# A layered matrix chain on eight cores: contiguous first tensors, other orders of the first and last products, later mask joins, wide sums

## The diff under test

The first weights of the query and key and the first x lie contiguously in HBM, one tensor for each piece that is loaded. The first block of M runs through its three kinds of product one half of the contraction at a time, and the later M groups claim their banks one after the other. The first query product waits for the high cut of M alone before its first products. GpSimd joins the masks only when VectorE has added all masks to the bias, and VectorE makes the last bias one step earlier. The sums over the partitions are two products with 512 columns and a square of ones; VectorE picks the diagonal of each 128 columns with the identity, reduces it and inverts it. In the last stage the products of the output and the adds go by head first and row tile second, and one square root and one reciprocal serve both row tiles. There are two warm-up products fewer.

```diff
-    wq_t = dram("wq_t", [P, T, d])
-    wk_t = dram("wk_t", [CP, P, 2, T, d])
+    wq_t = dram("wq_t", [T, P, d])
+    wk_first = dram("wk_first", [T, P, d])
+    wk_second = dram("wk_second", [P, T, d])
+    wk_t = dram("wk_t", [CP - 1, P, 2, T, d])
...
-    x_t = dram("x_t", [PAIRS, P, T * 2 * R])
+    x_first = dram("x_first", [T, P, 2 * R])
+    x_t = dram("x_t", [PAIRS - 1, P, T * 2 * R])
...
-    den_hi, den_lo, ones_r = sb("den_hi", [P, 2, R], F32R), sb("den_lo", [P, 2, R], F32R), sb("ones_r", [P, 2], F32R)
-    ident, ones = sb("ident", [P, P]), sb("ones", [P, 2])
+    den_hi, den_lo, ones_r = sb("den_hi", [P, 2, R], F32R), sb("den_lo", [P, 2, R], F32R), sb("ones_r", [P, P], F32R)
+    den_diag, denom = sb("den_diag", [P, 2 * ST, P]), sb("denom", [P, 2 * ST])
+    ident, ones = sb("ident", [P, P]), sb("ones", [P, P])
...
-    WARM_UPS = 10
+    WARM_UPS = 8
...
-        return 2 * LAST + 2 * s + h
+        return 2 * LAST + 2 * h + s
...
-            sp.dma_start(wk_raw[c][:, blocks, es], wk_t[c, :, blocks, es]).then_inc(wk_in[piece], 16)
+            if piece < T:
+                rows = wk_first[piece]
+            elif c == 0:
+                rows = wk_second
+            else:
+                rows = wk_t[c - 1]
+            sp.dma_start(wk_raw[c][:, blocks, es], rows).then_inc(wk_in[piece], 16)
...
-            for _ in range(WARM_UPS // 5):
+            for _ in range(WARM_UPS // 4):
...
+
+        def m_product(c, blocks, out, a, b, e, t, **kw):
+            return pe.matmul(out.rearrange("p (k e) -> p k e", k=2)[:, blocks],
+                             (wq_hi, wq_lo)[a][:, e, t * P:(t + 1) * P], (wk_hi, wk_lo)[b][c % 2][:, blocks, e, :], **kw)
+
+        def stage_first_m(k):
+
+            blocks = slice(k, k + 1)
+            for e in range(T):
+                landed = T + 1 if k else e + 1
+                for a, b in ((0, 0), (1, 0), (0, 1)):
+                    pe.wait_ge((wq_hi_ready, wq_lo_ready)[a], e + 1)
+                    pe.wait_ge((wk_hi_ready, wk_lo_ready)[b], landed)
+                    for t in range(T):
+                        done = m_product(0, blocks, first_m(k)[:, t, :], a, b, e, t,
+                                         start=a == b == e == 0, stop=b == 1 and e == T - 1)
+            done.then_inc(second_filled if k else filled, 1)
...
             f = fill("m", c)
-            claim(f, 1)
-            for blocks in (slice(0, 1), slice(1, 2)) if c == 0 else (slice(0, 2),):
...
-                for e in range(T):
-                    pe.wait_ge(wq_hi_ready, e + 1)
-                    pe.wait_ge(wk_hi_ready, landed(e))
-                    for t in range(T):
-                        product(t, 0, 0, e, start=e == 0, stop=False)
-                for e in range(T):
-                    pe.wait_ge(wq_lo_ready, e + 1)
-                    for t in range(T):
-                        product(t, 1, 0, e, start=False, stop=False)
-                for e in range(T):
-                    pe.wait_ge(wk_lo_ready, landed(e))
-                    for t in range(T):
-                        done = product(t, 0, 1, e, start=False, stop=e == T - 1)
-                if blocks == slice(1, 2):
-                    done.then_inc(second_filled, 1)
-                else:
-                    done.then_inc(filled, 1)
+            claim(f, 0)
+            for at, t in enumerate(halves_of(f)):
+                if at:
+                    claim(f, 1)
+                for a, b in ((0, 0), (1, 0), (0, 1)):
+                    pe.wait_ge((wk_hi_ready, wk_lo_ready)[b], c + T + 1)
+                    for e in range(T):
+                        done = m_product(c, slice(0, 2), half_of(f, t), a, b, e, t,
+                                         start=a == b == e == 0, stop=b == 1 and e == T - 1)
+            done.then_inc(filled, 1)
 
         def stage_first_q_high():
 
             f = fill("q", 0, 0)
-            pe.wait_ge(evicted, fill("m", 0) + 1)
+            pe.wait_ge(block_hi_ready, 1)
             for e in range(T):
                 pe.wait_ge(first_xt_hi, e + 1)
-                for t in halves_of(f):
-                    for a in range(2):
+                for a in range(2):
+                    if a > e:
+                        pe.wait_ge(evicted, fill("m", 0) + 1)
...
-                    pe.wait_ge(rdenom_ready, p if p == LAST else p - 1)
+                    pe.wait_ge(diag_ready, p if p == LAST else p - 1)
...
         def sum_probs(p):
@@ -533,12 +539,10 @@
             pe.wait_ge(maxes_ready, min(2 * p + 4, H - 2))
             if p == LAST:
                 pe.wait_ge(last_shifted, 2 * CP)
-            for h in range(2):
-                for s in range(ST):
-                    at = 2 * (ST * h + s)
-                    for den in (den_hi, den_lo):
-                        done = pe.matmul(ps_m[:, at:at + 2], den[:, h, s * P:(s + 1) * P], ones_r[:, :],
-                                         start=den is den_hi, stop=den is den_lo)
+
+            for den in (den_hi, den_lo):
+                done = pe.matmul(ps_m[:, :], ones_r[:, :], den[:, :, :].rearrange("p h r -> p (h r)"),
+                                 start=den is den_hi, stop=den is den_lo)
...
             pe.wait_ge(evicted, fill("z", ITEMS - 1, 1) + 1)
             pe.wait_ge(o_hi_ready, LAST + 1)
-            for s in range(ST):
-                for h in range(2):
+            for h in range(2):
+                for s in range(ST):
                     for b in range(2):
                         last_y_product(s, h, 0, 0, b, start=b == 0, stop=False)
-            pe.wait_ge(o_lo_ready, LAST + 1)
+                if h == 0:
+                    pe.wait_ge(o_lo_ready, LAST + 1)
+                    for s in range(ST):
+                        last_y_product(s, h, 0, 1, 0, start=False, stop=False)
+            pe.wait_ge(o_hi_ready, LAST + 2)
             for s in range(ST):
-                for h in range(2):
-                    last_y_product(s, h, 0, 1, 0, start=False, stop=False)
-            pe.wait_ge(o_hi_ready, LAST + 2)
-            for h in range(2):
                 for b in range(2):
-                    last_y_product(0, h, 1, 0, b, start=False, stop=False)
+                    last_y_product(s, 0, 1, 0, b, start=False, stop=False)
             pe.wait_ge(o_lo_ready, LAST + 2)
-            for h in range(2):
-                last_y_product(0, h, 1, 1, 0, start=False, stop=True).then_inc(y_ps, 1)
-            for h in range(2):
+            for s in range(ST):
+                last_y_product(s, 0, 1, 1, 0, start=False, stop=True).then_inc(y_ps, 1)
+            for s in range(ST):
+                last_y_product(s, 1, 0, 1, 0, start=False, stop=False)
                 for b in range(2):
-                    last_y_product(1, h, 1, 0, b, start=False, stop=False)
-                last_y_product(1, h, 1, 1, 0, start=False, stop=True).then_inc(y_ps, 1)
+                    last_y_product(s, 1, 1, 0, b, start=False, stop=False)
+                last_y_product(s, 1, 1, 1, 0, start=False, stop=True).then_inc(y_ps, 1)
...
-        stage_m(0)
+        stage_first_m(0)
+        stage_first_m(1)
         stage_first_q_high()
...
-        for s in range(ST):
-            act.wait_ge(moments_ready, s + 1)
-            act.activation(std[:, s:s + 1], moments[:, s, 1:2], ACT.Sqrt, bias=eps[:, :]).then_inc(std_ready, 1)
+        act.wait_ge(moments_ready, ST)
+        act.activation(std[:, :], moments[:, :, 1], ACT.Sqrt, bias=eps[:, :]).then_inc(std_ready, 1)
...
+        pool.wait_ge(bias_ready, CP)
         for c in range(CP):
             join_masks(c)
...
-        def invert_sums(p):
+        def pick_sums(p):
             dve.wait_ge(denom_ps, p + 1)
             if p:
-                dve.wait_ge(weight_ready, p)
-            dve.reciprocal(rdenom[:, :, :].rearrange("p h s -> p (h s)"),
-                           ps_m[:, 0:4 * ST].rearrange("p (s o) -> p s o", o=2)[:, :, 0]).then_inc(rdenom_ready, 1)
+                dve.wait_ge(rdenom_ready, p)
+
+            dve.tensor_tensor(den_diag[:, :, :], ps_m[:, :].rearrange("p (s q) -> p s q", q=P),
+                              ident[:, :].unsqueeze(1).to_broadcast([P, 2 * ST, P]), ALU.mult).then_inc(diag_ready, 1)
+
+        def invert_sums(p):
+            dve.wait_ge(diag_ready, p + 1)
+            dve.tensor_reduce(denom[:, :], den_diag[:, :, :], AX.X, ALU.add).then_inc(denom_ready, 1)
+            dve.wait_ge(denom_ready, p + 1)
+            dve.reciprocal(rdenom[:, :, :].rearrange("p h s -> p (h s)"), denom[:, :]).then_inc(rdenom_ready, 1)
 
...
-            dve.wait_ge(y_added, 2 * ST * LAST + (2 * s + 1 if h else 0))
+            dve.wait_ge(y_added, 2 * ST * LAST + (s + 1 if h else 0))
...
         def normalise():
+            for h in range(2):
+                for s in range(ST):
+                    add_last(s, h)
             for s in range(ST):
-                for h in range(2):
-                    add_last(s, h)
```

(48 more changed lines are left out.)

## The program it belongs to

```python
q, k, v = ((x @ W).reshape(h, n, d) for W in (Wq, Wk, Wv))    # n 2048, d 256, h 8
a = einsum('hnd,hmd->hnm', q, k) * d ** -0.5 + adj + adj
mask = adj == 0.0
a = softmax(where(mask, -1e6, a), axis=-1)
a = where(mask, 0.0, a)
out = einsum('hnm,hmd->hnd', a, v).transpose(1, 0, 2).reshape(n, h * d)
return layernorm(x + out @ Wout, axis=-1)
```

## Where the time went without the edit

| | |
|---|---|
| time, median of 3 runs | 399.57 us (399.45 to 400.42) |
| profiled execution, own time | 398.65 us |
| its span on the slowest core | 397.0 us (all cores 395.3 to 397.0) |
| granted TensorE clock, share of full | 0.995 to 0.997 |
| TensorE (PE) busy | 387.2 us, 98% of the span |
| weight loads (PEld) busy | 320.9 us, 81% |
| VectorE (DVE) busy | 261.6 us, 66% |
| ScalarE (ACT) busy | 167.2 us, 42% |
| GpSimd (POOL) busy | 188.8 us, 48% |
| chain that ended last | PE 94%, DMA 2%, DVE 2%, issue 1% |

### Its profile

One profiled execution on the slowest core, in us unless ns is written; L12 is line 12 of the kernel. 1 busy time (PEld: TensorE's weight loads), 2 busy tenths in 40 slices (PEclk: granted clock), 3 DMA queues, 4 the chain that ended last, 5 costly groups with the idle time before them and its releaser, 6 DMA issues.

```text
span 397.0 us, 5795 instructions; the slowest of 8 cores (395.3 to 397.0 us)
## 1 busy us (share of the span) xinstructions
PE 387.2 (98%) x1784; PEld 320.9 (81%) x1784; DVE 261.6 (66%) x304; ACT 167.2 (42%) x201; POOL 188.8 (48%) x115
## 2 busy tenths in 40 slices
PE   7999999999999999999999999999999999999993
PEld 7777888888888888888888888888888888888883
DVE  2778977789657485664647296753737486889634
ACT  3642432364433427244251726416160714576521
POOL 0378842459544518355361807538080722258310
PEclk9999999999999999999999999999999999999997
DMA  6992000010000001201000001201000000100000
GB/s 183 319 317 83 2 0 2 0 53 2 1 2 0 0 2 54 81 1 28 0 0 2 0 0 57 75 6 26 2 0 0 2 1 2 26 2 26 0 2 26
DMA packets 5212, 13.73 MB, mean 35 GB/s; under 512 B 576, under 2 KB 1344, under 8 KB 5184
## 3 DMA queue, kind: packets, MB, share of 16 engines
q1 hardware_dynamic: 4896, 13.11, 10.4%
q10 hardware_dynamic: 288, 0.26, 0.3%
HBM read 13.11 MB, written 0.26 MB: 34 GB/s over the span
## 4 chain that ended last, share of the span: by engine, by line
PE 94%; DMA 2%; DVE 2%; issue 1%; SPq 0%; ACT 0%; DVEq 0%; ACTq 0%
PE ps_ring L426 22%; PE ps_o L455 22%; PE ps_ring L400 21%; PE ps_ring L378 14%; PE ps_ring L390 7%; PE ps_o L545 2%; PE ps_ring L330 2%; DMA staging<-x_t 2%; PE ps_misc L540 1%; PE ps_ring L545 1%; PE ps_ring L359 1%; PE ps_misc L518 0%; PE ps_misc L511 0%; DVE acc L1224 0%; DVE logits L1111 0%
## 5 line engine op out<-in xcount | busy, mean ns | idle before, releaser
L979 POOL TENSOR_TENSOR logits<-logits,maxes 128x1024 f32<-128x1024 f32 x23 | 54.9, 2402 | 86.5 <-DVE keymax L1125 55.4
L794 ACT ACTIVATE z_hi<-ps_ring 128x1024 fp32r<-128x1024 f32 (+1 forms) x35 | 29.1, 853 | 104.8 <-PE ps_ring L426 104.8
L1095 DVE TENSOR_TENSOR qk_lo<-ps_ring,qk_hi 128x1024 fp32r<-128x1024 f32 (+1 forms) x34 | 34.6, 1033 | 50.4 <-ACT qk_hi L751 50.4
L1162 DVE TENSOR_TENSOR z_lo<-ps_ring,z_hi 128x1024 fp32r<-128x1024 f32 (+1 forms) x35 | 34.7, 1007 | 23.5 <-ACT z_hi L794 23.5
L1111 DVE TENSOR_TENSOR logits<-ps_ring,bias 128x1024 f32<-128x1024 f32 (+1 forms) x39 | 39.5, 1027 | 12.6 <-PE ps_ring L400 11.6
L751 ACT ACTIVATE qk_hi<-ps_ring 128x1024 fp32r<-128x1024 f32 (+1 forms) x34 | 28.9, 870 | 37.4 <-PE ps_ring L390 37.4
L1154 DVE TENSOR_TENSOR p_lo<-logits,p_hi 128x1024 fp32r<-128x1024 f32 x32 | 41.1, 1308 | 3.4 <-ACT logits L784 3.3
L426 PE MATMUL ps_ring<-p_hi,xa_hi 128*128 128x512 f32 x128 | 39.9, 393 | 0.0
L426 PE MATMUL ps_ring<-p_hi,xa_lo 128*128 128x512 f32 x128 | 39.5, 390 | 0.0
L1125 DVE TENSOR_TENSOR keymax<-keymax,logits 128x512 f32<-128x512 f32 x48 | 35.3, 735 | 6.4 <-DVE logits L1111 3.8
L779 ACT ACTIVATE p_hi<-logits 128x1024 fp32r<-128x1024 f32 x32 | 33.8, 1056 | 11.3 <-DVE logits L1149 7.1
(11 more groups left out here) (177 smaller groups left out, 719.2 us busy)
## 6 DMA issues: line engine op xcount, KB each, us to landing
bias<-adj_t SPq DMA_DIRECT2D x4, 512.0 KB, 12.5
wo_raw<-wout SPq DMA_DIRECT2D x8, 256.0 KB, 3.0
logits<-wv SPq DMA_DIRECT2D x4, 512.0 KB, 11.5
staging<-x_n SPq DMA_DIRECT2D x4, 512.0 KB, 3.6
logits<-wk_t SPq DMA_DIRECT2D x3, 512.0 KB, 9.3
staging<-x_t SPq DMA_DIRECT2D x3, 512.0 KB, 3.5
staging<-x_t SPq DMA_DIRECT2D x2, 256.0 KB, 6.6
wo_raw<-wq_t ACTq DMA_DIRECT2D x2, 128.0 KB, 5.8
```

Of the source, the lines that this page charges most:

```text
L979: pool.tensor_tensor(tile, tile, maxes[h][:, :].unsqueeze(1).to_broadcast([P, WIDE // R, R]), ALU.subtract).then_inc(shifted, 1)
L1095: done = dve.tensor_tensor(lo, ps[:, banks, :].rearrange("p t (h r) -> p t h r", h=2), hi, ALU.subtract)
L1162: done = dve.tensor_tensor(lo, ps[:, banks, :].rearrange("p t (k r) -> p t k r", k=2), hi, ALU.subtract)
```

## A guess before measuring

TensorE was taken to bound the kernel, with 94% of the chain of waits. Head 1.9, sums 2.0 and tail 0.5 us gave 4.4 us, so 395.2 us was expected, range 393.6 to 397.6 us.

## Measured

The kernel now needs 0.98% less time.

The kernel after the change took 396.59 us (median of 5 runs), the one before, beside it, 400.29 us; the ratio is 0.9902, with a 95% interval of 0.9883 to 0.992. The prediction was 395.2 us, 4.4 us faster; measured are 3.7 us by the medians and 3.9 us by the ratio, inside the range of 393.6 to 397.6 us. Some executions on each chip had cores at a lower granted clock for a hundred microseconds and more; the ratios and the medians of times leave such executions out. A span called one at full clock is that of a core whose mean granted clock was 0.994 or more, from whichever execution.

The account below looks back on a forecast made before the run.

Parts of the forecast that it names:

- banks claimed one by one: Early gaps: claiming M's banks half by half removes 0.25 us at 17.19 us and about as much at the next two M products: 0.6 us.
- Head: TensorE's early gaps, before the sums: four savings together 2.1 us, of which 1.9 us were counted.
- mask joins later: Bias product at 34.92 us, slow while GpSimd joins masks; joining later should remove TensorE's 0.6 us loss at 38.47 us.
- The start within it: First query product waiting for the cuts, gain put at 0.7 us; contiguous first tensors may give 0.2 us.
- M by halves and the wait for the high cut alone: First query product loses about 0.45 us waiting for the cuts; with these two changes the gain was put at 0.7 us.
- contiguous tensors: Start of the kernel: contiguous first tensors may give 0.2 us.
- Sums: Four pairs: two wide products replace eight narrow ones on TensorE, 0.5 us each, 2.0 us; VectorE's added work off the path.
- Tail: Behind TensorE's last product: alternating row tiles, one square root and a first add two products sooner give 0.5 us.
- The way to a slower kernel: Wide VectorE work delays a cut TensorE needs by about 1.5 us in four pairs: 6 us lost, 401.2 us; slower: chance 0.04.

## Afterwards

### Why the prediction was right, and where a term was off

The kernel became faster by 3.9 us (ratio 0.9902), and the main cause is that TensorE's stream got shorter. TensorE carries 94% of the chain of waits before the change, so most of what closes a gap or shortens a product in it comes back as time. At full clock the whole change took the median core's span from 396.3 to 392.2 us. Put in alone, the new orders of the head (products of M by halves, banks claimed one by one, masks joined later) gave 1.8 us of it, the largest part, the earlier first tensors 0.7 us, the wide sums 1.0 us and the last stage 0.7 us. These are spans of cores at full clock, taken on two chips, on which the kernel before had 396.2 and 396.3 us; only the head as a whole (ratio 0.9966, 0.9948 to 0.9983) and the last stage (0.997, 0.9954 to 0.9985) are also clear as times. By the starts of the same steps the whole change gave 1.7 us up to the first z product, 1.2 us (core by core) from there to the end of the last sums, and 0.9 us behind them. That the predicted 4.4 us and the measured 3.9 us lie so near is in part luck: the earlier start of the head and the sums together were put 1.3 us too high and the last stage 0.4 us too low, and a lower clock that the prediction did not foresee took 1.8 us on one chip from the new kernel and, as far as is known, from the old one too.

- **Head, predicted 1.9 us (banks claimed one by one 0.6, mask joins later 0.6, an earlier start): right in size at full clock, 1.7 us.** From the first query product to the first logits product the time fell from 17.2 to 16.6 us, which fits the 0.6 us put on the three bank claims. From there to the logits of the second item it fell from 11.6 to 10.9 us, where 0.6 us was put on the mask joins. With everything of the head but the loads put in, the bias product took 1.21 us instead of 2.31 us and the gap of 0.83 us before the second item's query product was gone; with the loads alone both stayed. In the rows of the kernel before, joins of GpSimd run beside the slow product, and in those after none do; the joins were not moved by themselves. The Trainium skill, page "SBUF — State Buffer", section "Who interferes with whom", says that a VectorE instruction with two SBUF inputs contends with a GpSimd instruction that reads SBUF. The trace agrees: 2.31 us beside the joins, 1.21 us without them. The later joins are no clean win: on one core at full clock the bias product fell beside another GpSimd cut and took 3.42 us, maxima beside the moved work took 4.56 us instead of 2.39 us, and TensorE lost 2.3 us, which set the time of that execution (396.62 us, where the median was 394.6 us).
- **The start within it, predicted 0.9 us (0.7 for M by halves and the wait for the high cut alone, 0.2 for contiguous tensors): too high.** The first product of M started 1.2 us earlier at full clock, but the first query product only 0.4 us. In between TensorE waits for the weights of the second block of M, 0.7 and 0.9 us on the two cores whose rows were read and from nothing to 2.5 us on others. Contiguous tensors did not bring that piece earlier: by medians over the cores, its load landed at 7.8 and 8.0 us in two executions of the new kernel, at 7.3 us in the profiled one of the old, and at 7.1 to 8.0 us in the other executions with either layout. With the orders alone the interval from the first product of M to the first query product fell from 3.8 to 3.4 us, with the whole change it grew to 4.6 us. So the prediction followed the cuts and took the landing for granted, and the 2.5 us of loads and orders put in alone are more than the 1.7 us that the head gave within the whole.
- **The clock, not foreseen.** On the first chip all cores of the new kernel ran about 15 us, from 17 us on, at a granted clock of 0.81; its profiled span fell by 2.0 us only, and its first logits product came 0.4 us later than before. The price is 8 products fewer in that stretch than at full clock, 1.8 us. With the head alone put in, on a second chip, each span of the die that had been at full clock showed it, and that die gained nothing, while the die that already had it with the old kernel gained 1.2 us and with it the kernel 1.4 us. The time still fell on that chip because the slower die sets it, and that die paid for the stretch before the change as well. That the old kernel paid for it on the first chip too is likely (it took 400.3 us there, and its one profiled execution 398.65 us) but not shown. What brings the stretch on, the earlier start or the closed gaps, is not shown either. With the wide sums alone put in, the mean clock of that slower die was 0.980 instead of 0.985, and the kernel gained nothing as a time (ratio 1.0004, 0.9987 to 1.0022).
- **Sums, predicted 2.0 us, measured 1.0 us by spans and 1.2 us by starts: the mis-sized term.** The eight narrow products were put at about 1.0 us with their first load, and set against two bare wide products of 0.46 us. The interval from the last product before the sums to the first one behind them is 1.04 us before and 0.69 us after, since a leading slot of 0.23 us belongs to both. That is 0.35 us for each of four pairs, 1.4 us. And VectorE's added work was not all off the path: with the last pair but one the weights are now made behind more of its work, and on the core read TensorE waits 0.2 us twice, at 339 us for a cut of GpSimd and at 347 us for one of VectorE, which the kernel before doesn't. That stretch, from the third sums to the fourth, took 58.9 us before and 59.3 us after, on every core. Counted from the end of each sums to the end of the next, the last pair gained nothing (59.7 us before, 59.8 us after), and the two before it 0.47 us each.
- **Tail, predicted 0.5 us, measured 0.9 us: too small.** From the first last add to the end of the last scaling the time fell from 5.0 to 4.1 us, and the first add came 0.15 us sooner behind the last sums, where the prediction counted two products of 0.12 us. A dependent add followed its predecessor at about 0.6 us, an independent one at 0.4 us (four in 1.66 us); the estimate counted the shared square root but too little for that. The end of the span came 2.1 us behind the last scaling before and 2.25 us after, so 0.9 us of the 1.05 us reached the time. With the last stage alone put in, VectorE's rows take the same times.
- **The way to a slower kernel, VectorE delaying TensorE by 1.5 us in each pair**, did not happen: at full clock the loss is 0.4 us, in one pair.

### What to carry to other kernels

When one engine carries the chain, a product stream is sized from start to start of its neighbours, in the old form and the new, with the same lead in both. Work added to a helper engine has to be followed to the pair in which that engine has the least slack, here the last but one. A head that is made denser should be judged on each die by span and granted clock, and by more than one execution: a gap closed at full clock can come back as a lower clock, and the slowest die decides whether that is paid. Work that is moved away from one collision should be followed to its new neighbours on every core, not on one. And independent steps put between dependent ones are worth more in the last microseconds than their count suggests.

### What the runs showed of the hardware that was not expected

The granted clock has a third level. On two of three chips it was 0.8125 for 13 to 20 us, from 14 to 18 us on for most cores and from 25 us on for two, and on one die stretches of 4 to 8 us at the same level followed (at 160, 184 and 254 us for instance). Cores shared them in pairs to within 0.3 us. The level rose again each time while TensorE stayed busy. The Trainium skill, page "TensorE: Matmul & The Clock Gate", section "Seeing it yourself", tells of a limiter that takes the whole die to 13/16 of the clock when several of its cores run dense products, and holds it while the load lasts. The level agrees with the traces; the holding doesn't, as the clock came back after about 15 us with all cores still busy, and on the third chip most cores ran the whole kernel without it. Nor was it always the whole die: in the profiled execution of the orders alone two cores kept 0.8125 from 12.5 us on for 163 us, beside two cores of their die at full clock.

The lower usual level, 1.2 GHz, appeared too. On four cores of the experiments the granted clock was 0.5 for 3.4 us, from 9 to 12 us on, after pauses among the first products (on three of them 1.3 to 2.5 us in one piece), and their spans were 2 to 3.5 us above the median of their die's other cores. Pauses of 2.0 and 2.5 us on two cores of the new kernel on the third chip brought no such stretch.

At 0.8125 the products with 512 columns follow each other at 0.263 us, at full clock at 0.228 us. That is a factor of 1.15, where the two clocks differ by 1.23: at full clock the stream does not follow the clock all the way, and what holds it back no run shows. Two rows show it, four such products of the same step at full clock (before, first chip) and at 0.81 (after):

```profile
24.84 1.07 PE L390 MATMUL ps_ring<-xa_lo,m_hi 128*128 128x512 f32 x4
```

```profile
24.78 1.22 PE L396 MATMUL ps_ring<-xa_lo,m_hi 128*128 128x512 f32 x4
```
